# Decayed keys of an attention's five levels: from six GpSimd products to one and a chain of ten ScalarE passes

### What does this kernel compute?

```python
q = jnp.exp(rmsnorm(q, rms_scale))
k = jnp.exp(rmsnorm(k, rms_scale))
lam = jnp.exp(-jnp.exp(time_decay)).reshape(Hh, Dd)
...
def step(carry, inp):
    A, z = carry
    qt, kt, vt = inp
    A = lam[None, :, :, None] * A + kt[..., None] * vt[..., None, :]
    z = lam[None] * z + kt
    St = jnp.einsum('bhi,bhij->bhj', qt, A)
    Zt = jnp.einsum('bhi,bhi->bh', qt, z)
```

### What was edited?

GpSimd's first product now decays each key only to the end of its block of 4 tokens, and the five products into `kc` are gone from GpSimd. ScalarE does the rest, from the smallest level up: it copies the left halves into `kc`, then writes them back into `dk` times lam to the power h, so that `dk` is decayed to the end of blocks of 2h tokens, and goes on to the next level. Each of these ten passes (128 x 512 each) waits for the one before. Eight normalised tiles of the next batch (`new_token`) stand between them; before, they stood together behind the copies of `v` and `vT`. The whole chain stands ahead of those copies. `qc` takes powers 1 to h where it took 0 to h - 1, and the wait of `core` on `kc` becomes one on the end of the chain, `kend`.

```diff
                 def operands(b, first):
                     pool.wait_ge(S["exp"], 2 * b + 2)
-                    TT(tiles(dk[:, :]), tiles(kk[:, :]), rpw[:, 1:P + 1].unsqueeze(1).broadcast_to([P, TILES, P]),
-                       ALU.mult).then_inc(S["kend"], 1)
+                    TT(blocks(dk[:, :]), blocks(kk[:, :]), rpw[:, P + 1 - NEAR:P + 1].unsqueeze(1).broadcast_to([P, SEQ // NEAR, NEAR]),
+                       ALU.mult).then_inc(S["knear"], 1)
                     TT(near[0], q[:, :], kk[:, :], ALU.mult).then_inc(S["qk"], 1)
                     if not first:
                         pool.wait_ge(S["scoreB"], KS * b)
-                    for l, h in enumerate(LEVELS):
-                        ins = TT(kc[:, l, :].rearrange("p (n c) -> p n c", c=h), left(kk[:, :], h),
-                                 rpw[:, P - h:P].unsqueeze(1).broadcast_to([P, SEQ // (2 * h), h]), ALU.mult)
-                    ins.then_inc(S["kc"], 1)
                     TT(tiles(qin[:, :]), tiles(q[:, :]), pw[:, 1:P + 1].unsqueeze(1).broadcast_to([P, TILES, P]), ALU.mult).then_inc(S["qin"], 1)
...
+                def decayed(b, last):
+                    per = 2 * NL - 1
+                    for i in range(2 * NL):
+                        l = NL - 1 - i // 2
+                        h = LEVELS[l]
+                        kept = kc[:, l, :].rearrange("p (n c) -> p n c", c=h)
+                        if i:
+                            act.wait_ge(S["actK"], per * b + i)
+                        if i % 2 == 0:
+                            ins = nc.scalar.copy(kept, left(dk[:, :], h))
+                        else:
+                            ins = nc.scalar.activation(left(dk[:, :], h), kept, ACT.Copy, scale=pw[:, h:h + 1])
+                        ins.then_inc(S["actK" if i < per else "kend"], 1)
+                        if not last and i < TILES:
+                            new_token(b + 1, i)
+
                 def operands(b, first, last):
+                    act.wait_ge(S["knear"], b + 1)
+                    if not first:
+                        act.wait_ge(S["scoreB"], KS * b)
+                    if not last:
+                        act.wait_ge(S["turned"], 2 * b + 2)
+                    decayed(b, last)
                     act.wait_ge(S["v"], b + 1)
                     nc.scalar.copy(flat(v), two_banks(2)).then_inc(S["vsb"], 1)
                     act.wait_ge(S["vT"], b + 1)
                     nc.scalar.copy(vT[:, :], two_banks(6)).then_inc(S["vTsb"], 1)
-                    if not last:
-                        new_tokens(b + 1, False)
...
                 def core(b, first, last):
-                    pe.wait_ge(S["kc"], b + 1)
+                    pe.wait_ge(S["kend"], b + 1)
...
                         ins = TT(qc[:, l, :].rearrange("p (n c) -> p n c", c=h), right(q[:, :], h),
-                                 pw[:, 0:h].unsqueeze(1).broadcast_to([P, SEQ // (2 * h), h]), ALU.mult)
+                                 pw[:, 1:h + 1].unsqueeze(1).broadcast_to([P, SEQ // (2 * h), h]), ALU.mult)
```

More of the change, by code:

```diff
@@ L509, in attention @@
         S = {n: m.sem(n) for n in (
-            "in lam ready shift xn res turned hs diff mix proj projc xvc ss ssv root rms rb qn exp "
-            "v vT g vc01 vc23 vc4 kt u Zs rzb nearp nearc vsb vTsb gsb vcsb ktsb qk kend kc qc qin near1 near23 um state rz rg "
+            "in lam knear actK ready shift xn res turned hs diff mix proj projc xvc ss ssv root rms rb qn exp "
+            "v vT g vc01 vc23 vc4 kt u Zs rzb nearp nearc vsb vTsb gsb vcsb ktsb qk kend qc qin near1 near23 um state rz rg "
             "scoreA scoreB maskA maskB maskC av att wo x2 dveM dveO dveC dveF").split()}
@@ L563, in _, with new_token @@
             def _(act):
[L564 to L570, removed]
+                def new_token(b, t):
+                    n = b * TILES + t
+                    ins = nc.scalar.activation(xn[:, t, :], H[:, n, :], ACT.Identity, bias=shift2[:, bass.ds(n, 1)], scale=rstd2[:, bass.ds(n, 1)])
+                    if t == TILES - 1:
+                        ins.then_inc(S["xn"], 1)
                 def residual(b):
@@ L656, in _ @@
                 act.wait_ge(S["shift"], 1)
-                new_tokens(0, True)
+                for t in range(TILES):
+                    new_token(0, t)
                 keep_turned(0)
```

### What did one profiled run look like?

The page is one execution under the profiler, slowest core; times in us unless marked ns, Lnnn a source line. Parts: engine busy times, 40 slices in busy tenths (PEclk is TensorE's granted clock), DMA queues, the critical chain, the costliest instruction groups (busy, mean ns, idle before and its releaser), DMA issues. The chain is left out here.

```text
span 1704.1 us, 26335 instructions
## 1 busy us (share of the span) xinstructions
PE 1295.9 (76%) x9481; PEld 1019.0 (60%) x9481; DVE 1066.8 (63%) x2370; ACT 617.7 (36%) x1187; POOL 448.4 (26%) x300
## 2 busy tenths in 40 slices
PE   4637889898888879973766759884838988867876
PEld 3526667676676647732766648663737877753443
DVE  3828778877977734456676685665154669653443
ACT  2554455454544233424667603321100110013332
POOL 0014523441543100000000037888612213300010
PEclk9969999899989979986555559887859999988998
DMA  3000000000000001131000012335360000000011
GB/s 129 0 15 0 2 2 0 0 0 0 0 0 0 2 25 31 37 110 22 0 0 0 0 40 52 64 62 151 50 180 1 0 1 0 0 0 13 26 30 31
DMA packets 59993, 45.84 MB, mean 27 GB/s; under 512 B 13511, under 2 KB 54426, under 8 KB 58906
## 3 DMA queue, kind: packets, MB, share of 16 engines
q1 hardware_dynamic: 48644, 36.33, 7.1%
q0 software_dynamic: 11264, 8.66, 3.7%
q10 hardware_dynamic: 22, 0.01, 0.0%
HBM read 27.94 MB, written 17.04 MB: 26 GB/s over the span
## 5 line engine op out<-in xcount | busy, mean ns | idle before, releaser
L1527 POOL DMA_INDIRECT ex_sel<-rows,moe_lists x64 | 78.4, 1224 | 461.0 <-DVE moe_lists L1563 441.8
L1325 PE MATMUL banks<-moe_W,all_LM 128*128 (+1 forms) x512 | 117.2, 424 | 59.7 <-DVE all_HX L1429 56.7
L1325 PEld LDWEIGHTS banks<-moe_W,all_LM 128*128 128x128 f32 x512 | 112.3, 332 | 61.1 <-issue 57.9
L2344 PE MATMUL banks<-sc_YF,sc_inv 128*128 128x256 f32 x448 | 104.7, 398 | 23.9 <-POOL sc_YF L2387 23.9
L1467 POOL DMA_INDIRECT acc<-moe_y,moe_lists x64 | 108.2, 1691 | 31.9 <-issue 18.6
L2344 PEld LDWEIGHTS banks<-sc_YF,sc_inv 128*128 128x128 f32 x448 | 89.7, 201 | 38.8 <-issue 17.9
L984 DVE TENSOR_TENSOR at_pm<-banks,at_see 128x768 f32<-128x768 f32 x64 | 58.3, 952 | 71.5 <-PE banks L802 71.4
L2377 ACT COPY all_HX<-banks 128x512 f32<-128x512 f32 x32 | 18.8, 586 | 213.0 <-PE banks L2344 142.2
L802 PE MATMUL banks<-at_qc,at_kc 32*128 32x128 f32 x1280 | 78.1, 306 | 11.4 <-ACT at_pm L635 6.4
L635 ACT COPY at_pm<-banks 32x128 f32<-32x128 f32 (+1 forms) x192 | 56.6, 295 | 73.7 <-PE banks L802 71.8
L802 PEld LDWEIGHTS banks<-at_qc,at_kc 32*128 32x128 f32 x1280 | 63.1, 198 | 32.8 <-ACT at_pm L635 9.6
(11 more groups left out here) (505 smaller groups left out, 3225.3 us busy)
## 6 DMA issues: line engine op xcount, KB each, us to landing
tok_tok<-in_x SPq DMA_DIRECT2D x4, 1024.0 KB, 7.9
acc<-all_HX SPq DMA_DIRECT2D x16, 256.0 KB, 2.3
rows<-rl_xn SPq DMA_DIRECT2D x16, 256.0 KB, 2.4
ex_W<-in_L_ffn_W SPq DMA_DIRECT2D x16, 256.0 KB
out<-ff_yo SPq DMA_DIRECT2D x16, 256.0 KB, 2.3
all_LM<-in_c_fwd SPq DMA_DIRECT2D x1, 2816.0 KB, 11.0
sc_inv<-in_c_inv SPq DMA_DIRECT2D x1, 2816.0 KB, 10.1
ex_sel<-rows,moe_lists POOLq DMA_INDIRECT x64, 2.8
```

The lines of the kernel that those rows point to most:

```text
L1325: ins = nc.tensor.matmul(ps[u % 2][:, q, :], R[u][:, P * q:P * q + P], W2[:, i * 4 + u, :, :].rearrange("p a b -> p (a b)"), start=True, s ...
L1527: nc.gpsimd.indirect_dma_start(sel[e % 2][:, c, :], None, rows, bass.IndirectOffsetOnAxis(ap=lists[:, e, c:c + 1], axis=0)).then_inc(s_gat ...
L2344: ins = nc.tensor.matmul(pz[j % 4][:, W_ * h:W_ * h + W_], inv[:, at[c, h] + mat, :], YF[:, c, src, :], start=(n == 0), stop=(n == 2 * len ...
```

### How fast was the old version?

| | before |
|---|---|
| time, median of 3 runs | 1706.69 us (1705.88 to 1707.2) |
| profiled execution: own time / span | 1705.86 us / 1704.1 us |
| busy in the span: PE, DVE, ACT, POOL | 1295.9, 1066.8, 617.7, 448.4 us |
| POOL L547, the level keys `kc` | x40, 75.7 us, 1925 ns each |
| one batch (247.60 to 306.50 us): PE, DVE, ACT, POOL busy | 49.86, 47.17, 29.57, 23.10 us of 58.90 us |
| TensorE clock granted in that batch | 0.97 |

### What was expected?

VectorE was taken to set the pace before, and ScalarE's chain holding back TensorE after. Six loop batches gaining 10 us, with the first and last batch, sum to about 11 us: 1696 us, range 1687 to 1706.

### Faster or slower?

The kernel needs nearly the same time, 0.48% less.

| | before | after |
|---|---|---|
| median of 20 runs | 1708.41 us (1705.25 to 1714.63) | 1700.85 us (1694.56 to 1704.16) |
| ratio to before, 95% interval | | 0.9952 (0.9941 to 0.9963) |
| profiled execution: own time / span | 1705.86 / 1704.1 us | 1703.65 / 1701.9 us |
| busy: PE, DVE, ACT, POOL | 1295.9, 1066.8, 617.7, 448.4 us | 1304.7, 1030.1, 664.6, 380.0 us |

The change gained 7.6 us; the interval of the ratio allows 6.3 to 10.1 us. The two profiled executions lie only 2.2 us apart, so no single span tells the gain. It is read batch by batch.

The account below looks back on a forecast made before the run.

Parts of the forecast that it names:

- this lock: VectorE's five qc products: VectorE and GpSimd exclude each other on SBUF-only products; five take about 3.4 us, VectorE ready some 4 us sooner.
- The limit behind it: ScalarE's chain, 9.35 us, plus v's copy, 1.01 us, holds back TensorE, whose sums end 1.45 us later than before.
- The term of the loop batches: Six loop batches: VectorE goes on near 268.3 us instead of 270.1 us, 1.7 us gained in each, 10 us together.
- The term of the first batch: First batch, whose v copy was early before: should gain about nothing or lose one us.
- The last batch: Last batch, which has no tokens in ScalarE's chain: should gain two us.
- The way to the other side: ScalarE's ten passes each pay 0.3 us more, chain grows 3 us, about 1716 us; chance of slower 0.11.

### Why was the prediction right, and where its sizes were off?

The kernel became 7.6 us faster (ratio 0.9952, interval 0.9941 to 0.9963); 1696 us, 11 us less than before, was forecast as the likeliest time, in a range of 1687 to 1706 us, and 1700.85 us was measured.

**Main cause.** In each batch VectorE makes five qc products, and GpSimd locked it out of some of them. Before, they took 6.59 us, since two GpSimd products fell among them: qin, which GpSimd makes behind the five level products, and the difference of hs for the next batch. After the change they take 3.11 us. They also start 1.57 us earlier, because the level products no longer stand beside two of VectorE's steps ahead of them (1.21 and 1.35 us instead of 2.29 and 2.97 us). So they end 17.35 us after GpSimd's dk product instead of 22.40 us. With the level products taken off GpSimd and nothing put in their place, the kernel took 1688.1 us where before took 1708.7 us. The forecast named this lock and sized it well: it expected 3.4 us for the five products, and VectorE ready 18.3 us after the dk product.

**The limit behind it.** The forecast said that the gain would be cut by TensorE, which waits for v's copy, which stands behind ScalarE's chain. That is what the trace shows: VectorE waits 3.63 us for TensorE, and TensorE 1.16 us for v's copy. With v copied in the middle of the chain, the same work took 1691.5 us, and 1688.2 us with the copy two passes later.

**The term of the loop batches was too large.** The forecast expected 1.7 us in each of six, 10 us in all. It is measured here by the dv product, VectorE's step after qc, which needs TensorE's sums too and now waits for them: it came 1.35 us sooner in four batches and 0.64 us in two, 6.7 us in all. TensorE's sums came 1.82 us later, counted from GpSimd's dk product, and not 1.45 us: that product took 2.41 us instead of 2.00 us, which the forecast did not foresee, and ScalarE's ten passes and eight tokens took 263.31 - 254.30 = 9.01 us, a little less than the 9.35 us that were summed. In the two poorer batches the kernel before had neither hold-up among its qc products: they began 17.9 us after the dk product, 2.1 us later than elsewhere, with TensorE late too, and took 3.1 us. TensorE's granted clock was 0.57 and 0.56 in the first 7 us of these two batches, and 0.76 to 1.00 in the other four. The forecast took the one batch that it read for all six.

**The term of the first batch was too small.** The forecast put it at nothing or a loss of 1 us; its dv product came 2.45 us later. That TensorE would have to wait there was seen; not seen was that its granted clock would fall to 0.50 over a wait of 7.55 us, so that the forty level matmuls took 7.58 us instead of 4.70 us. With v copied ahead of the chain in that batch alone, its dv product came 3.5 us sooner.

**The last batch** gained 2.0 us, as forecast, but with some luck: its first 7 us ran at a granted clock of 1.00. In two other kernels with the same order of ScalarE's work there, and a clock of 0.51, its dv product came 0.9 to 1.0 us later. The corrected sum is 6.7 + 2.0 - 2.45 = 6.2 us, read from one execution of each kernel; the times allow 6.3 to 10.1 us.

**What the forecast did not read** is which GpSimd products met which qc products. It went by GpSimd's load, and that was enough: with the level products gone, qc is over 17.35 us after the dk product, before the 18.81 us at which the difference came in the batch before the change. But the load is not the whole cause. With the five products put back on GpSimd beside the chain, the kernel still took only 1704.9 us and its qc products 4.91 us, since the chain makes ScalarE, and with it the difference, late (20.6 us after the dk product), and only qin was left to hold qc up. And in the kernel before, one wait more, so that the difference follows qc, brought the qc products to 4.91 us and the time to 1703.6 us, with nothing moved to ScalarE: much of the gain needed no other engine.

**The way to the other side did not come about.** ScalarE's dependent passes would each have had to pay 0.3 us more than the 0.616 us summed for them. (By the forecast's own terms TensorE's sums would then have come 268.2 + 3 - 270.12 = 1.1 us behind VectorE's old end and not 1.3 us, which gives about 1715 us.) In the last batch, without tokens between them, ten passes take 551.97 - 544.96 = 7.01 us, 0.70 us each where a copy in a row of five takes 0.54 us. With eight tokens between them they take 9.01 us, 1.2 us less than the two rows would one after the other (7.01 and 3.19 us).

**What stays open.** Why GpSimd's dk product takes 2.4 us with the table of the change and 2.0 us with the old one; why the kernel in which that table is spread out to 128 columns measured 3 us less than the kernel after, more than its trace accounts for; and what sets TensorE's clock low at the start of some batches.

### What carries over to other kernels?

Where two engines lock each other out, look for which of their instructions fall together, not only for how much each does: a wait that lets a product follow the other engine's burst can be worth nearly as much as moving work away (1703.6 us against 1700.9 us here). When work is moved to an engine, put it behind, or between, the short copies that others wait for; here the order within one engine's list decided some 10 us. Look at the first and the last pass of a pipeline on their own, since a wait that the loop hides lies open there, and a long one can cost TensorE its clock too (0.97 to 0.50 over 7.55 us here).

### What was not expected of the hardware?

- GpSimd's product of 128 x 1024 elements took 2.00 us with one table of powers, 2.41 us with four columns of the same table read again and again, and 2.36 us with those four spread out to 128 columns; with the first table put back in the same kernel it took 2.00 us again.
- ScalarE's normalised tiles, put between dependent passes, are more than a third hidden: eight of them take 3.19 us in a row, and they lengthen the chain from 7.01 to 9.01 us, by 2.0 us.
- A scaled pass of 128 x 512 elements on ScalarE (a power for each partition) takes 707 ns where a plain copy of the same shape takes 602 ns.
